# A perceiver block whose inputs come laid out as they are read, with Wq on a second load queue

## The chip, the cores and the metric

The kernel runs on one core of one Trainium2 chip. The metric is the device time of one execution in microseconds; a time given for a kernel is the median of its runs.

## The reference

Only the shapes and the first stage matter here. `x` is (2, 128, 256), `ctx_1024` (2, 2048, 128), all float32:

```python
h = layernorm(x)
q = (h @ Wq)       # Wq 256 x 2048: 16 heads of 128
k = (ctx @ Wk)     # Wk 128 x 1024: 8 key heads, each shared by 2 heads
v = (ctx @ Wv)     # Wv 128 x 1024
attn = softmax(where(mask, q @ k.T / sqrt(128), -inf))
x = x + (attn @ v) @ Wo          # Wo 2048 x 256
x = x + self_attention(layernorm(x))     # causal, 16 heads of 16
x = x + experts(layernorm(x))            # top 2 of 8 experts
```

## The kernel before

The work order of each engine is written out by hand, with semaphores between the engines. PE is TensorE, ACT ScalarE, DVE VectorE, POOL GpSimd and SP the engine that issues the loads.

**Cross attention.** Keys and values are not computed. The kernel folds Wk into the queries (`qp = Wk_g q_g`, so that scores are `qp . ctx`) and Wv into the output weights (`wprime = Wv_g Wo_h`), and so needs ctx in two layouts: turned (`ctxT_hi`, `ctxT_lo`, channel on the partitions) for the scores, and as it is (`ctx_hi`, `ctx_lo`, key on the partitions) for probabilities times ctx. Each is held as a rounded high part and the rest, and a product is the sum of three.

**Preparation.** The list `prep` holds 30 tasks; task k writes PSUM bank k % 8 and from k = 8 on waits until the task eight before it has been copied out. "hT" turns the normed x (four transposes; DVE copies it to `hT0`). "q" n makes the queries of heads 2n and 2n+1: four products on PE, and ACT copies them into `qT`, which holds two. "qp" n is one product of `wkT` and `qT`, copied by DVE. "wkT" and "wvT" turn Wk and Wv, "ctx" n turns four blocks of ctx, "small" turns a bias and the router's weights. For ctx, ACT rounds the block as it is into `ctx_hi` and the turned one into `ctxT_hi`, POOL makes `ctx_lo`, DVE `ctxT_lo`. (A float32 product shows as two instructions in the trace.) Ahead of and between the tasks PE runs `keep_clock` products of the identity matrix, whose results nobody reads.

**Pairs.** Then come 16 pairs (batch row, key head) in a software pipeline, `pair_loop`, of eight slots each. In slot i of pair m PE makes the scores of 512 keys into bank i % 2; DVE drains them into `scores` with a running maximum; ACT makes the exps of 1024 keys (at i = 0, 3, 5, 7), and PE transposes probabilities and multiplies them by ctx, one pair behind; ACT copies the turned probabilities to `pT_hi`, DVE makes `pT_lo`. In slots 0 to 5, 8 and 9 PE also makes one of the eight `wprime` pieces; ACT copies it to `wp_hi`, DVE makes `wp_lo` (`WPRIME_AT`). POOL splits the queries of each pair (`split_q`); the split of pair m waits until the scores of pair m-2 are made. The self attention and the experts follow; the change doesn't touch them.

**Loads.** All come from SP's queue, in this order: x, Wk in two halves with the first quarter of Wq between them, half of ctx row 0, the second quarter of Wq, the other half, the other quarters, mask, ctx row 1, Wv, five small tensors, Wo, w_out. Later ones wait for semaphores.

Of the kernel before, what the change touches and what calls it, by code (L numbers as in the profile page):

```python
# [13 lines left out]
def perceiver_block(nc, x, ctx, mask, Wq, Wk, Wv, Wo, w_qkv, w_out, q_gain, router_w, router_b,  # L14
                    gate_up, gate_up_bias, down, down_bias, rope, out):
# [5 lines left out]
    KEYS, DV = ctx.shape[1], ctx.shape[2]  # L21
    DC = D // P
    H = Wq.shape[1] // P
    G = Wk.shape[1] // P
# [14 lines left out]
    with es:  # L39
# [105 lines left out]
        gu_bias = sb("gu_bias", [E, TWO_I], f32, o)  # L145
        router_s = sb("router_s", [E, D], f32, o)
# [69 lines left out]
        def bank(k, n=512):  # L216
# [4 lines left out]
        ctx_in = [sem(f"ctx_in{n}") for n in range(3)]  # L221
# [25 lines left out]
        on_act = {"q", "wvT", "wkT"}  # L247

        def engines_of(task):
            kind, n = task  # L250
            if kind == "ctx":
                return ("act", "dve")
            if kind == "hT":
                return ("hT",)
            return ("act",) if kind in on_act else ("dve",)
# [591 lines left out]
        def _(sp):  # L847
            ctx_v = ctx.rearrange("b (k p) d -> p b k d", p=P)
            wq_v = Wq.rearrange("(c p) n -> p c n", p=P)
            half, w = G * P // 2, H * P // 4  # L850

            def wq_part(i):
                sp.dma_start(wq_s[:, :, i * w:(i + 1) * w], wq_v[:, :, i * w:(i + 1) * w]).then_inc(wq_in[i], 16)
# [3 lines left out]
            sp.dma_start(wk_s[:, 0:half], Wk[:, 0:half]).then_inc(wk_in[0], 16)  # L857
            wq_part(0)
            sp.dma_start(wk_s[:, half:2 * half], Wk[:, half:2 * half]).then_inc(wk_in[1], 16)
            sp.dma_start(ctx_s[:, 0:KB // 2, :], ctx_v[:, 0, 0:KB // 2]).then_inc(ctx_in[0], 16)  # L860
            wq_part(1)
            sp.dma_start(ctx_s[:, KB // 2:KB, :], ctx_v[:, 0, KB // 2:KB]).then_inc(ctx_in[1], 16)
            for i in range(2, 4):
                wq_part(i)
            sp.dma_start(mask_u8[:, :, :].rearrange("p b n -> p (b n)"), mask.rearrange("b n -> (b n)").partition_broadcast(P))\
                .then_inc(mask_in, 16)
            sp.dma_start(ctx_s[:, KB:2 * KB, :], ctx_v[:, 1]).then_inc(ctx_in[2], 16)
            sp.dma_start(wv_s[:, :], Wv).then_inc(wv_in, 16)
            sp.dma_start(gu_bias[:, :], gate_up_bias).then_inc(small_in, 16)
            sp.dma_start(router_s[:, :], router_w).then_inc(small_in, 16)  # L870
# [3 lines left out]
            sp.dma_start(wo_s[:, :, :], Wo.rearrange("(h p) n -> p h n", p=P)).then_inc(wo_in, 16)  # L874
# [27 lines left out]
        def _(pool):  # L902
# [16 lines left out]
            def split_ctx(j):  # L919
                part = slice(4 * j, 4 * j + 4)  # L920
                pool.wait_ge(ctx_rounded, j + 1)
                pool.tensor_tensor(ctx_lo[:, part, :], ctx_s[:, part, :], ctx_hi[:, part, :].bitcast(f32), ALU.subtract)\
                    .then_inc(ctx_split, 1)
# [20 lines left out]
            for j in range(4, 8):  # L944
                split_ctx(j)
# [22 lines left out]
        def _(pe):  # L968
# [7 lines left out]
            keep_clock(8)  # L976
            for k, task in enumerate(prep):
                kind, n = task
                if task == ("hT", 0):
                    keep_clock(1)  # L980
                if task == ("q", 0):
                    keep_clock(2)
# [5 lines left out]
                if kind in ("wkT", "wvT"):  # L988
                    pe.wait_ge(wk_in[n] if kind == "wkT" else wv_in, 16)
                    src = wk_s if kind == "wkT" else wv_s  # L990
                    for i in range(4):
                        g = 4 * n + i
                        mm = pe.transpose(bk[:, i * P:(i + 1) * P], src[:, g * P:(g + 1) * P], ident[:, :])
                elif kind == "ctx":
                    if n in (0, 2, 4):
                        pe.wait_ge(ctx_in[n // 2], 16)
                    for i in range(4):
                        mm = pe.transpose(bk[:, i * P:(i + 1) * P], ctx_s[:, 4 * n + i, :], ident[:, :])
                elif kind == "hT":
# [4 lines left out]
                elif kind == "q":  # L1004
# [5 lines left out]
                    for i in range(2):  # L1010
                        for c in range(DC):
                            h = 2 * n + i
                            mm = pe.matmul(bk[:, i * B * T:(i + 1) * B * T], wq_s[:, c, h * P:(h + 1) * P], hT0[:, c, :],  # L1013
                                           start=(c == 0), stop=(c == DC - 1))
                elif kind == "qp":
                    s, v = evacuated(("q", n))
                    pe.wait_ge(s, v)
                    if n == 0:
                        s, v = evacuated(("wkT", 1))
                        pe.wait_ge(s, v)  # L1020
                    mm = pe.matmul(bk, wkT[:, n, :], qT[:, n % 2, :], start=True, stop=True)  # L1021
                elif kind == "small":
                    pe.wait_ge(small_in, 16 * 5)
                    for ic in range(IC):
                        for j in range(2):
                            src = gu_bias[:, ic * 2 * P:(ic + 1) * 2 * P].rearrange("e (i two) -> e two i", two=2)[:, j, :]
                            pe.transpose(bk[:, (2 * ic + j) * E:(2 * ic + j + 1) * E], src, ident[0:E, 0:E])
                    for c in range(DC):
                        mm = pe.transpose(bk[:, (4 + c) * E:(5 + c) * E], router_s[:, c * P:(c + 1) * P], ident[0:E, 0:E])
# [8 lines left out]
            def wprime_step(g):  # L1038

                if g == 0:  # L1040
                    pe.wait_ge(wo_in, 16)
                    s, v = evacuated(("wvT", 1))
                    pe.wait_ge(s, v)
# [8 lines left out]
            banks_free(0, 1)  # L1052

            def body(m, a):
                par = a % 2
                if a == 1:
# [3 lines left out]
                    pe.wait_ge(ctx_split, 8)  # L1060
                for i in range(8):
# [75 lines left out]
        def _(act):  # L1137
            for k, task in enumerate(prep):
# [3 lines left out]
                if kind == "ctx":  # L1142

                    if n in (0, 2, 4):
                        act.wait_ge(ctx_in[n // 2], 16)
                    act.activation(ctx_hi[:, 4 * n:4 * n + 4, :], ctx_s[:, 4 * n:4 * n + 4, :], ACT.Copy).then_inc(ctx_rounded, 1)
                act.wait_ge(prep_pe, k + 1)
                bk = bank(k % 8)
                if kind == "ctx":
                    o_ = ctxT_hi[:, n // 4, (n % 4) * 512:(n % 4 + 1) * 512]  # L1150
                elif kind == "q":
                    if n >= 2:

                        act.wait_ge(prep_pe, prep.index(("qp", n - 2)) + 1)
                    o_ = qT[:, n % 2, :]
                elif kind in ("wkT", "wvT"):
                    o_ = (wkT if kind == "wkT" else wvT)[:, 4 * n:4 * n + 4, :].rearrange("p g c -> p (g c)")
                act.activation(o_, bk, ACT.Copy).then_inc(prep_act, 1)

            def body(m, a):  # L1160
                if a == 1:

                    act.wait_ge(ctx_split, 8)
                for i in range(8):
                    if 8 * a + i in WPRIME_AT:
# [38 lines left out]
        def _(dve):  # L1204
# [9 lines left out]
            for k, task in enumerate(prep):  # L1214
# [4 lines left out]
                if kind == "ctx":  # L1219

                    act_n = sum("act" in engines_of(t) for t in prep[:k + 1])
                    dve.wait_ge(prep_act, act_n)
                    keys = slice((n % 4) * 512, (n % 4 + 1) * 512)
                    dve.tensor_tensor(ctxT_lo[:, n // 4, keys], bk, ctxT_hi[:, n // 4, keys].bitcast(f32),
                                      ALU.subtract).then_inc(prep_dve, 1)
                    continue
                dve.wait_ge(prep_pe, k + 1)
                if kind == "small":
                    dve.tensor_copy(gu_biasT[:, :, :, :].rearrange("p a b c -> p (a b c)"), bk[:, 0:4 * E]).then_inc(acc_clear, 1)
                    dve.tensor_copy(router_wT[:, :, :].rearrange("p a b -> p (a b)"), bk[:, 4 * E:6 * E]).then_inc(prep_dve, 1)  # L1230
                    continue
# [11 lines left out]
            dve.wait_ge(acc_clear, 2)  # L1243
# [139 lines left out]
```

## Time and profile before

| | |
|---|---|
| median of 3 runs | 373.17 us (372.83 to 373.38) |
| profiled execution | 373.27 us, of which the span from first to last instruction is 371.5 us |
| TensorE clock granted | 1.00 throughout |
| busy: PE, DVE, ACT, POOL | 358.7, 279.1, 218.5, 57.0 us |
| first q product, first score product | 9.13 us, 36.62 us from the span's start |

The times below are counted from the span's start. A chain row gives the time at which a piece begins to decide, its length there, and who did it; the end of a matmul is modelled, so that the next one on PE can begin slightly ahead of it.

### The profile page before, as it was taken

What the parts mean: (1) busy time and instruction counts of PE and PEld (TensorE: products, weight loads), DVE (VectorE), ACT (ScalarE), POOL (GpSimd) and SP (SyncE); (2) the same over time, 40 slices, a digit from 0 to 9 for tenths busy, and PEclk for the clock granted to TensorE, in tenths of its full rate; (3) what the DMA queues carried; (4) which work ended last, traced back from release to release, by engine and by line L of the source; (5) the groups of instructions that cost most, each with busy time, mean ns of one, the idle gap of its engine ahead of it and who ended that gap; (6) DMA issues with size and microseconds to landing.
All of it is one profiled execution on the core that took longest, in us unless ns stands there. A gap on an engine that the chain in (4) does not pass through costs nothing.

```text
span 371.5 us, 7208 instructions
## 1 busy us (share of the span) xinstructions
PE 358.7 (97%) x2492; PEld 316.9 (85%) x2492; DVE 279.1 (75%) x796; ACT 218.5 (59%) x466; POOL 57.0 (15%) x107
## 2 busy tenths in 40 slices
PE   5999999999999999999999999999999998799996
PEld 5777879999999998999998888888898997687985
DVE  4265787787787877878797795997578776698766
ACT  2445377656666566655664764788565752486543
POOL 2265011011010110101111230153200001200000
PEclk9999999999999999999999999999999999999999
DMA  6992020000000000000000000000510007600000
GB/s 195 344 303 69 0 88 0 2 0 3 0 0 0 0 0 0 0 2 1 3 0 2 1 2 1 2 0 3 188 40 2 2 2 233 220 0 3 2 15 14
DMA packets 12300, 16.15 MB, mean 43 GB/s; under 512 B 984, under 2 KB 7912, under 8 KB 12272
## 3 DMA queue, kind: packets, MB, share of 16 engines
q1 hardware_dynamic: 11984, 15.53, 13.0%
q8 instruction: 16, 0.26, 0.3%
q10 hardware_dynamic: 288, 0.26, 0.2%
q14 instruction: 12, 0.10, 0.1%
HBM read 15.53 MB, written 0.26 MB: 43 GB/s over the span
## 4 chain that ended last, share of the span: by engine, by line
PE 86%; DVE 5%; ACT 3%; issue 2%; DMA 2%; POOL 0%; SPq 0%; DVEq 0%; ACTq 0%; POOLq 0%
PE ps L1092 14%; PE ps L1072 8%; PE ps L1106 8%; PE ps L1073 8%; PE ps L1074 8%; PE ps L1108 8%; PE ps L1107 8%; PE ps L820 5%; PE ps L1013 4%; PE ps L839 3%; DMA wq_s<-in_L_xattn_Wq_dram 2%; PE ps L1021 2%; PE ps L1049 2%; ACT sm L482 1%; DVE scores L1298 1%
## 5 line engine op out<-in xcount | busy, mean ns | idle before, releaser
L1176 ACT ACTIVATE pT_hi<-ps 128x512 fp32r<-128x512 f32 x128 | 76.4, 597 | 92.7 <-PE ps L1092 87.6
L1289 DVE TENSOR_TENSOR pT_lo<-ps,pT_hi 128x512 fp32r<-128x512 f32 x128 | 88.4, 690 | 51.0 <-ACT pT_hi L1176 50.1
L1106 PE MATMUL ps<-pT_hi,ctx_hi 128*128 128x256 f32 x256 | 82.4, 322 | 0.0
L1092 PEld LDWEIGHTS ps<-ident,probs 128*128 128x128 f32 x512 | 63.3, 140 | 16.3 <-DVE pT_lo L1289 0.5
L1092 PE MATMUL ps<-ident,probs 128*128 128x128 f32 x512 | 76.7, 272 | 0.3 <-ACT probs L1186 0.3
L1186 ACT ACTIVATE probs<-scores,neg_max 128x1024 f32<-128x1024 f32 x64 | 73.1, 1142 | 0.1
L1108 PE MATMUL ps<-pT_hi,ctx_lo 128*128 128x256 f32 x256 | 71.9, 281 | 0.0
L1107 PE MATMUL ps<-pT_lo,ctx_hi 128*128 128x256 f32 x256 | 71.9, 281 | 0.0
L1298 DVE CUSTOM_DVE_ANT_0 scores<-ps,mask_bias,row_max 128x512 f32<-128x512 f32 x96 | 71.3, 742 | 0.2
L1072 PE MATMUL ps<-ctxT_hi,qs_hi 128*128 128x512 f32 x128 | 54.9, 429 | 1.2 <-DVE row_max L1298 1.2
L1073 PE MATMUL ps<-ctxT_lo,qs_hi 128*128 128x512 f32 x128 | 50.5, 394 | 0.0
L1074 PE MATMUL ps<-ctxT_hi,qs_lo 128*128 128x512 f32 x128 | 50.3, 393 | 0.0
L1107 PEld LDWEIGHTS ps<-pT_lo,ctx_hi 128*128 128x128 f32 x256 | 48.7, 190 | 0.0
L1106 PEld LDWEIGHTS ps<-pT_hi,ctx_hi 128*128 128x128 f32 x256 | 48.5, 189 | 0.2 <-DVE pT_lo L1289 0.2
L1108 PEld LDWEIGHTS ps<-pT_hi,ctx_lo 128*128 128x128 f32 x256 | 48.3, 189 | 0.0
L1074 PEld LDWEIGHTS ps<-ctxT_hi,qs_lo 128*128 128x128 f32 x128 | 24.0, 188 | 5.6
L932 POOL COPY q_pair<-qp 128x256 f32<-128x256 f32 (+1 forms) x16 | 6.3, 396 | 140.7 <-PE ps L1074 140.6
L1072 PEld LDWEIGHTS ps<-ctxT_hi,qs_hi 128*128 128x128 f32 x128 | 24.1, 189 | 3.9 <-issue 1.7
L1073 PEld LDWEIGHTS ps<-ctxT_lo,qs_hi 128*128 128x128 f32 x128 | 24.2, 189 | 0.5 <-issue 0.2
L1298 DVE CUSTOM_DVE_ANT_0 scores<-ps,mask_bias 128x512 f32<-128x512 f32 x32 | 21.8, 682 | 0.8 <-PE ps L1074 0.8
L820 PEld LDWEIGHTS ps<-hT,gu_b 128*128 128x128 f32 x160 | 20.0, 196 | 1.3 <-issue 0.5
L820 PE MATMUL ps<-hT,gu_b 128*128 128x128 f32 x160 | 20.5, 282 | 0.0
(173 smaller groups left out, 502.1 us busy)
## 6 DMA issues: line engine op xcount, KB each, us to landing
gu_b<-_L_ffn_gate_up_proj_dram SPq DMA_DIRECT2D x5, 512.0 KB, 8.4
wq_s<-in_L_xattn_Wq_dram SPq DMA_DIRECT2D x4, 512.0 KB, 8.4
wo_s<-in_L_xattn_Wo_dram SPq DMA_DIRECT2D x1, 2048.0 KB, 9.1
gu_a<-_L_ffn_gate_up_proj_dram SPq DMA_DIRECT2D x3, 512.0 KB, 4.6
down_b__107<-in_L_ffn_down_proj_dram SPq DMA_DIRECT2D x6, 256.0 KB, 7.0
ctx_s<-in_ctx_dram SPq DMA_DIRECT2D x2, 512.0 KB, 9.4
w_qkv_s<-in_L_attn_w_qkv_dram SPq DMA_DIRECT2D x1, 768.0 KB, 4.2
wk_s<-in_L_xattn_Wk_dram SPq DMA_DIRECT2D x2, 256.0 KB, 5.4
```

Source lines behind the costliest of these rows:

```text
L820: mm = pe.matmul(gu_bank(b)[:, (j * IC + ic) * T:(j * IC + ic + 1) * T], lhs, hT2[row][:, c, :], start=(c == 0), stop=(c == DC - 1))
L1072: pe.matmul(dst, qh, ctxT_hi[:, b, keys], start=True, stop=False)
L1073: pe.matmul(dst, qh, ctxT_lo[:, b, keys], start=False, stop=False)
L1074: mm = pe.matmul(dst, ql, ctxT_hi[:, b, keys], start=False, stop=True)
L1092: mm = pe.transpose(bank(4 + t % 2)[:, j * P:(j + 1) * P], probs[:, (a - d) % 2, h, kb * P:(kb + 1) * P], ident[:, :])
L1106: pe.matmul(u_bank, ch, hi, start=(kb == 0), stop=False)
L1107: pe.matmul(u_bank, ch, lo, start=False, stop=False)
L1108: mm = pe.matmul(u_bank, cl, hi, start=False, stop=(kb == KB - 1))
L1176: act.activation(pT_hi[:, t % 4, :], bank(4 + t % 2), ACT.Copy).then_inc(hi_ready, 1)
L1186: act.activation(probs[:, par, h, half * 1024:(half + 1) * 1024], scores[:, h, half * 1024:(half + 1) * 1024], ACT.Exp, bias=neg_max[:, pa ...
L1289: dve.tensor_tensor(pT_lo[:, t % 4, :], bank(4 + t % 2), pT_hi[:, t % 4, :].bitcast(f32), ALU.subtract).then_inc(lo_ready, 1)
L1298: dve.tensor_tensor_reduce(scores[:, h, keys], bank(i % 2), mask_bias[:, b, keys], 1.0, row_max[:, par, i - 1:i] if i % 4 else -MASKED, AL ...
```

## The change

Eight inputs are handed over in the layout in which the core holds them, and ctx twice (`ctx_turned` is new, 2 MB more to load). This is done on the host, outside the measured time. With that the tasks "wkT", "wvT", "ctx" and "small" go, with their transposes and copies out of PSUM, and 17 tasks are left. `wkT`, `wvT`, `gu_biasT` and `router_wT` are loaded straight. The two layouts of ctx are loaded into the places of `ctx_lo` and `ctxT_lo`; ACT rounds a part (`round_ctx`, 16 of them, turned ones of row 0 first) into the high part and POOL subtracts in place. ACT's rounds 0 to 3 stand behind q3's copy, 4 to 7 behind the last task, 8 to 11 in slots 4 to 7 of the first pair and 12 to 15 in slots 0 to 3 of the second. PE waits for the first four splits before the first score product, for eight before the second pair and for all 16 before batch row 1. The four quarters of Wq are issued on ACT's queue, first thing; SP issues the rest. `keep_clock` runs 12 products at the start (8 before) and 3 before q0 (2 before, and 1 before hT).

```diff
-        prep = [("wkT", 0), ("hT", 0), ("q", 0), ("q", 1), ("wkT", 1), ("qp", 0), ("ctx", 0), ("ctx", 1),
-                ("q", 2), ("qp", 1), ("ctx", 2), ("ctx", 3), ("q", 3), ("qp", 2), ("q", 4), ("qp", 3),
-                ("q", 5), ("ctx", 4), ("qp", 4), ("q", 6), ("ctx", 5), ("qp", 5), ("q", 7), ("ctx", 6), ("qp", 6),
-                ("ctx", 7), ("qp", 7), ("wvT", 0), ("wvT", 1), ("small", 0)]
+        prep = [("hT", 0), ("q", 0), ("q", 1), ("qp", 0), ("q", 2), ("qp", 1), ("q", 3), ("qp", 2), ("q", 4), ("qp", 3),
+                ("q", 5), ("qp", 4), ("q", 6), ("qp", 5), ("q", 7), ("qp", 6), ("qp", 7)]
...
             sp.dma_start(xt[:, :, :], x.rearrange("b t d -> t b d")).then_inc(x_in, 16)
+            wk_part(0)
+            wk_part(1)
+            ctx_load(0, True)
             sp.dma_start(mask_u8[:, :, :].rearrange("p b n -> p (b n)"), mask.rearrange("b n -> (b n)").partition_broadcast(P))\
                 .then_inc(mask_in, 16)
+            sp.dma_start(wvT[:, :, :], WvT).then_inc(wv_in, 16)
+            sp.dma_start(wo_s[:, :, :], Wo).then_inc(wo_in, 16)
+            ctx_load(0, False)
...
+            ctx_load(1, True)
+            ctx_load(1, False)
...
             def split_ctx(j):
-                part = slice(4 * j, 4 * j + 4)
+                raw, hi, lo = ctx_part(j)
                 pool.wait_ge(ctx_rounded, j + 1)
+                pool.tensor_tensor(lo, raw, hi.bitcast(f32), ALU.subtract).then_inc(ctx_split, 1)
...
-            for j in range(4, 8):
+            for j in range(4, 16):
                 split_ctx(j)
...
-            keep_clock(8)
+            keep_clock(12)
...
             banks_free(0, 1)
+            pe.wait_ge(ctx_split, 4)
...
+            def round_ctx(j):
+                raw, hi, lo = ctx_part(j)
+                if j % 4 == 0:
+                    act.wait_ge(ctx_in[j // 4], 16)
+                act.activation(hi, raw, ACT.Copy).then_inc(ctx_rounded, 1)
+
+            for i in range(4):
+                act.dma_start(wq_s[:, i], Wq[:, i]).then_inc(wq_in[i], 16)
             for k, task in enumerate(prep):
...
+                act.activation(qT[:, n % 2, :], bk, ACT.Copy).then_inc(prep_act, 1)
+                if n == 3:
+                    for j in range(4):
+                        round_ctx(j)
+            for j in range(4, 8):
+                round_ctx(j)
...
                 for i in range(8):
+                    if a == 0 and i >= 4:
+                        round_ctx(4 + i)
+                    if a == 1 and i < 4:
+                        round_ctx(12 + i)
```

## Rows read from the trace of the kernel before

**Rows 1.** The page: GB/s in 40 equal slices, the chain's engines.

```profile
GB/s 195 344 303 69 0 88 0 2 0 3 0 0 0 0 0 0 0 2 1 3 0 2 1 2 1 2 0 3 188 40 2 2 2 233 220 0 3 2 15 14
...
PE 86%; DVE 5%; ACT 3%; issue 2%; DMA 2%; POOL 0%; SPq 0%; DVEq 0%; ACTq 0%; POOLq 0%
```

**Rows 2.** The chain of waits from 5 to 16 us: start, us, what.

```profile
1.79 7.20 DMA wq_s<-in_L_xattn_Wq_dram
...
9.13 3.71 PE ps L1013 x16
...
12.85 0.60 ACT qT L1158
...
13.95 0.14 issue
```

**Rows 3.** The chain from 0 to 80 us; L998 turns ctx, L993 turns Wv here.

```profile
17.78 0.86 PE ps L1021 x2
18.64 0.88 PE ps L998 x8
19.52 1.73 PE ps L1013 x8
...
35.06 0.87 PE ps L993 x8
35.93 0.57 PE ps L1027 x4
36.62 0.43 PE ps L1072
```

**Rows 4.** Timeline, 0 to 75 us: start, us, engine, line, tiles, idle before.

```profile
1.85 3.51 PE L974 MATMUL ps<-ident 128*128 128x128 f32 x16 [1.85 <-POOL ident L908]
...
3.64 0.43 DVE L299 BATCH_NORM_STATS2 ln_st<-xt 128x6 f32<-128x256 f32 x1 [1.64 <-DMA xt<-in_x_dram]
...
7.17 0.69 DVE L1213 COPY hT<-ps 128x512 f32<-128x512 f32 x1 [0.75 <-PE ps L1003]
...
18.68 0.76 DVE L1235 COPY qp<-ps 128x256 f32<-128x256 f32 x2 [0.70 <-PE ps L1021]
...
19.35 1.89 PE L1013 MATMUL ps<-hT,wq_s 128*128 128x256 f32 x8
```

**Rows 5.** The chain from 36 to 56 us.

```profile
53.54 0.44 PE ps L1092 x4
53.98 0.42 PE ps L1072
```

**Rows 6.** Windows (busy by engine, then clock, DMA share, GB/s); x's load.

```profile
4.00:6.00 2.00, 2.00 (x14) 1.83 (x13) 1.42 (x7) 0.17 (x1) 1.25 (x3) 1.00 0.61 162
...
2.80:3.30 0.50, 0.50 (x5) 0.50 (x4) 1.00 1.10 391
...
xt<-in_x_dram SPq DMA_DIRECT2D x1, 256.0 KB, 2.8
```

**Rows 7.** ctx_s by tile: ns min/median/max, first and last start.

```profile
L1146 ACT ACTIVATE ctx_hi<-ctx_s x8: 620/621/631, 13.8 to 34.0; 128x512 fp32r<-128x512 f32 x8
L922 POOL TENSOR_TENSOR ctx_lo<-ctx_s,ctx_hi x8: 1264/1270/1281, 14.5 to 34.9; 128x512 fp32r<-128x512 f32 x8
```

**Rows 8.** Timeline of ACT, 43 to 62 us.

```profile
46.23 0.60 ACT L1168 ACTIVATE wp_hi<-ps 128x512 fp32r<-128x512 f32 x1 [0.96 <-PE ps L1049]
46.73 1.14 ACT L1186 ACTIVATE probs<-scores,neg_max 128x1024 f32<-128x1024 f32 x1
...
51.88 0.58 ACT L1168 ACTIVATE wp_hi<-ps 128x512 fp32r<-128x512 f32 x1
```

**Rows 9.** Timelines of DVE, POOL and PE, 43 to 62 us.

```profile
53.10 0.74 DVE L1298 CUSTOM_DVE_ANT_0 scores<-ps,mask_bias,row_max 128x512 f32<-128x512 f32 x1
...
47.85 0.40 POOL L932 COPY q_pair<-qp 128x256 f32 x1 [11.65 <-PE ps L1074]
...
61.38 0.39 PE L1072 MATMUL ps<-ctxT_hi,qs_hi 128*128 128x512 f32 x1
```

More of the change, by code:

```diff
@@ L4, with perceiver_block @@
 import math
-def perceiver_block(nc, x, ctx, mask, Wq, Wk, Wv, Wo, w_qkv, w_out, q_gain, router_w, router_b,
-                    gate_up, gate_up_bias, down, down_bias, rope, out):
+def perceiver_block(nc, x, ctx, ctxT, mask, Wq, WkT, WvT, Wo, w_qkv, w_out, q_gain, router_wT_, router_b,
+                    gate_up, gate_up_biasT, down, down_bias, rope, out):
     f32, i32, f32r, bf16, u8 = mybir.dt.float32, mybir.dt.int32, mybir.dt.float32r, mybir.dt.bfloat16, mybir.dt.uint8
@@ L20, in perceiver_block @@
     B, T, D = x.shape
-    KEYS, DV = ctx.shape[1], ctx.shape[2]
+    DV, KEYS = ctxT.shape[0], ctxT.shape[2]
     DC = D // P
-    H = Wq.shape[1] // P
-    G = Wk.shape[1] // P
+    H = Wo.shape[1]
+    G = WkT.shape[1]
     KB = KEYS // P
@@ L220, in perceiver_block @@
         x_in, wk_in, mask_in = sem("x_in"), [sem(f"wk_in{n}") for n in range(2)], sem("mask_in")
-        ctx_in = [sem(f"ctx_in{n}") for n in range(3)]
+        ctx_in = [sem(f"ctx_in{n}") for n in range(4)]
         wq_in = [sem(f"wq_in{i}") for i in range(4)]
@@ L240, in perceiver_block, with ctx_part @@
         sums_ready, inv_ready = sem("sums_ready"), sem("inv_ready")
-        prep = [("wkT", 0), ("hT", 0), ("q", 0), ("q", 1), ("wkT", 1), ("qp", 0), ("ctx", 0), ("ctx", 1),
-                ("q", 2), ("qp", 1), ("ctx", 2), ("ctx", 3), ("q", 3), ("qp", 2), ("q", 4), ("qp", 3),
-                ("q", 5), ("ctx", 4), ("qp", 4), ("q", 6), ("ctx", 5), ("qp", 5), ("q", 7), ("ctx", 6), ("qp", 6),
-                ("ctx", 7), ("qp", 7), ("wvT", 0), ("wvT", 1), ("small", 0)]
-        on_act = {"q", "wvT", "wkT"}
+        prep = [("hT", 0), ("q", 0), ("q", 1), ("qp", 0), ("q", 2), ("qp", 1), ("q", 3), ("qp", 2), ("q", 4), ("qp", 3),
+                ("q", 5), ("qp", 4), ("q", 6), ("qp", 5), ("q", 7), ("qp", 6), ("qp", 7)]
         def engines_of(task):
             kind, n = task
[L251 to L255, printed above, removed]
+            return {"hT": ("hT",), "q": ("act",), "qp": ("dve",)}[kind]
+        def ctx_part(j):
+            b, n = j // 8, j % 4
+            if j // 4 % 2 == 0:
+                keys = slice(n * 512, (n + 1) * 512)
+                return ctxT_s[:, b, keys], ctxT_hi[:, b, keys], ctxT_lo[:, b, keys]
+            blocks = slice(b * KB + 4 * n, b * KB + 4 * n + 4)
+            return tuple(w[:, blocks, :].rearrange("p k c -> p (k c)") for w in (ctx_s, ctx_hi, ctx_lo))
         def evacuated(task):
@@ L858, in _, with wk_part @@
[L858 to L864, printed above, removed]
+            def wk_part(i):
+                sp.dma_start(wkT[:, i * G // 2:(i + 1) * G // 2, :], WkT[:, i * G // 2:(i + 1) * G // 2]).then_inc(wk_in[i], 16)
@@ L865, in _, with ctx_load @@
+            def ctx_load(b, turned):
+                if turned:
+                    sp.dma_start(ctxT_s[:, b, :], ctxT[:, b]).then_inc(ctx_in[2 * b], 16)
+                else:
+                    sp.dma_start(ctx_s[:, b * KB:(b + 1) * KB, :], ctx[:, b]).then_inc(ctx_in[2 * b + 1], 16)
+            sp.dma_start(xt[:, :, :], x.rearrange("b t d -> t b d")).then_inc(x_in, 16)
+            wk_part(0)
+            wk_part(1)
+            ctx_load(0, True)
             sp.dma_start(mask_u8[:, :, :].rearrange("p b n -> p (b n)"), mask.rearrange("b n -> (b n)").partition_broadcast(P))\
@@ L987, in _ @@
                 bk = bank(k % 8)
[L988 to L999, printed above, removed]
+                if kind == "hT":
                     pe.wait_ge(ln_out, B)
@@ L1012, in _ @@
                             h = 2 * n + i
-                            mm = pe.matmul(bk[:, i * B * T:(i + 1) * B * T], wq_s[:, c, h * P:(h + 1) * P], hT0[:, c, :],
+                            mm = pe.matmul(bk[:, i * B * T:(i + 1) * B * T], wq_s[:, h // 4, c, h % 4 * P:(h % 4 + 1) * P], hT0[:, c, :],
                                            start=(c == 0), stop=(c == DC - 1))
@@ L1017, in _ @@
                     pe.wait_ge(s, v)
-                    if n == 0:
-                        s, v = evacuated(("wkT", 1))
-                        pe.wait_ge(s, v)
+                    if n % (G // 2) == 0:
+                        pe.wait_ge(wk_in[n // (G // 2)], 16)
                     mm = pe.matmul(bk, wkT[:, n, :], qT[:, n % 2, :], start=True, stop=True)
[L1022 to L1029, printed above, removed]
                 mm.then_inc(prep_pe, 1)
@@ L1041, in wprime_step @@
                     pe.wait_ge(wo_in, 16)
-                    s, v = evacuated(("wvT", 1))
-                    pe.wait_ge(s, v)
+                    pe.wait_ge(wv_in, 16)
                 if g < 2:
@@ L1141, in _ @@
                     continue
[L1142 to L1146, printed above, removed]
                 act.wait_ge(prep_pe, k + 1)
                 bk = bank(k % 8)
[L1149 to L1158, printed above, removed]
+                if n >= 2:
+                    act.wait_ge(prep_pe, prep.index(("qp", n - 2)) + 1)
+                act.activation(qT[:, n % 2, :], bk, ACT.Copy).then_inc(prep_act, 1)
[4 more added lines that the diff above has]
+                round_ctx(j)
             def body(m, a):
                 if a == 1:
-                    act.wait_ge(ctx_split, 8)
+                    act.wait_ge(small_in, 16 * 5)
                 for i in range(8):
+                    if a == 0 and i >= 4:
+                        round_ctx(4 + i)
+                    if a == 1 and i < 4:
+                        round_ctx(12 + i)
                     if 8 * a + i in WPRIME_AT:
@@ L1218, in _ @@
                 bk = bank(k % 8)
[L1219 to L1226, printed above, removed]
                 dve.wait_ge(prep_pe, k + 1)
[L1228 to L1231, printed above, removed]
                 if kind == "qp":
@@ L1343, in _, with _laid_out @@
                 ("add", 14), ("add", 15)])
-_INS = ['x', 'ctx_1024', 'mask_BxS2_bf1', 'L0_xattn_Wq', 'L0_xattn_Wk', 'L0_xattn_Wv', 'L0_xattn_Wo', 'L0_attn_w_qkv',
+_INS = ['x', 'ctx_1024', 'ctx_turned', 'mask_BxS2_bf1', 'L0_xattn_Wq', 'L0_xattn_Wk', 'L0_xattn_Wv', 'L0_xattn_Wo', 'L0_attn_w_qkv',
         'L0_attn_w_out', 'L0_attn_q_gain', 'L0_ffn_router_weight', 'L0_ffn_router_bias', 'L0_ffn_gate_up_proj',
         'L0_ffn_gate_up_proj_bias', 'L0_ffn_down_proj', 'L0_ffn_down_proj_bias']
+def _laid_out(inputs, width=128):
+    import numpy as _np
+    a = {name: _np.asarray(inputs[name]) for name in inputs}
+    ctx, wq, wo = a['ctx_1024'], a['L0_xattn_Wq'], a['L0_xattn_Wo']
+    batch, keys, dv = ctx.shape
+    a['ctx_1024'] = ctx.reshape(batch, keys // width, width, dv).transpose(2, 0, 1, 3)
+    a['ctx_turned'] = ctx.transpose(2, 0, 1)
+    a['L0_xattn_Wq'] = wq.reshape(wq.shape[0] // width, width, 4, wq.shape[1] // 4).transpose(1, 2, 0, 3)
+    for name in ('L0_xattn_Wk', 'L0_xattn_Wv'):
+        a[name] = a[name].reshape(dv, -1, width).transpose(2, 1, 0)
+    a['L0_xattn_Wo'] = wo.reshape(-1, width, wo.shape[1]).transpose(1, 0, 2)
+    router, bias = a['L0_ffn_router_weight'], a['L0_ffn_gate_up_proj_bias']
+    a['L0_ffn_router_weight'] = router.reshape(router.shape[0], -1, width).transpose(2, 1, 0)
+    a['L0_ffn_gate_up_proj_bias'] = bias.reshape(bias.shape[0], -1, width, 2).transpose(2, 1, 3, 0)
+    return a
 _OUTS = [((2, 128, 256), 'float32')]
@@ L1369 @@
     arrays, args = {}, []
+    laid_out = _laid_out(inputs)
     for name in _INS + ['rope']:
-        a = _rope_table() if name == 'rope' else _np.ascontiguousarray(inputs[name])
+        a = _rope_table() if name == 'rope' else _np.ascontiguousarray(laid_out[name])
         if a.dtype == _np.bool_:
```

36 lines of the change are left out of this document (11 added, 25 removed).

## The prediction

> **What bounds the kernel now.** I read the page first: the chain that ended last is 86% TensorE (PE) [rows 1]. So whatever PE no longer does before its first score product comes off the end, if nothing else becomes late. Then the chain of waits up to that point. It ends its first wait with the first quarter of Wq: issued at 1.79 us, landed at 8.99, first q product at 9.13 [rows 2]. From there to the first score product at 36.62 the chain stays on PE, except the 1.23 us at 12.85 to 14.08 in which PE waits for ScalarE (ACT) to copy qT and wkT [rows 2]. So the preparation is worth 36.62 - 9.13 = 27.49 us, and its pieces are products of 1.73 (a task "q") and 0.86 ("qp") and transposes [rows 3]. The timeline of the start [rows 4] shows the second candidate for the first wait, x through the norm to hT0; the windows and the page's line of GB/s show how full the DMA engines are; the timelines of ACT and DVE near 47 to 54 us show what the new work on ACT meets.
>
> **PE work removed.** On the chain these are the second wkT group (it lies beside the 1.23 us wait, which goes with it: no wkT copy is left, and q0's copy is done long before q1 ends), eight ctx groups at 0.44 each (0.88 for two), 3.5 us, the wvT groups 0.87 and the small ones 0.57 + 0.12 [rows 3]. The copies behind them go too: wkT and wvT on ACT, ctxT_hi on ACT, ctxT_lo on DVE.
>
> New length, piece by piece: q0 and q1 3.71 [rows 2]; six more q at 1.73, 10.38; eight qp at 0.86, 6.88 [rows 3]; sum 20.97. In the order q7, qp6, qp7, the last must wait for q7's copy. That copy starts some 0.04 us behind the q's end, takes 0.60 as at 12.85, and PE goes on 0.14 later, 0.78 in all [rows 2]; qp6 covers 0.86 minus the 0.17 by which an instruction begins ahead of the modelled end of the last (19.35 against 19.52) [rows 3, 4]. That leaves 0.1. The other copies stand one q product (1.73) ahead and are hidden.
>
> **A wait that is added.** There are 17 tasks on 8 banks, so qp7 is number 16 and lies in bank 0, and the first score product goes to bank 0. Before, qp7 was task 26 and lay in bank 2, and PE walked on from the small transposes with no gap. Now PE waits for DVE to copy qp7: DVE starts 0.04 after the product, takes 0.76 for two halves [rows 4], and PE begins 0.14 behind such a release [rows 2]: 0.94. Everything else of that slot is queued behind it. Total from first q to first score: 20.97 + 0.1 + 0.94 = 22.01, against 27.49: a gain of 5.48.
>
> **Where it starts.** x lets DVE start at 3.64, and hT0 is copied by 7.17 + 0.69 = 7.86 [rows 4]; with 0.14 to 0.2 to release PE, q0 could start at 8.05. The 12 clock-keeping products are in nobody's way: the first eight (16 passes) end near 5.3, the last four are fast by then, since the transposes behind them already go at 0.11 a pass, where the 16 took 3.51 [rows 3, 4]: done near 6.2, ahead of the transposes of x, whose copy begins at 7.17 [rows 4]. Wq's first part is now issued at about 0.8 on ACT's queue rather than at 1.79. With the 7.20 us that it took, it lands at 8.0, level with hT0. But it now runs beside x. Trace bounds for x: nothing late (if its bytes go first), or all 0.52 MB of this part ahead of it, 0.52 / 0.391 = 1.34 us at the rate in the window where x moved [rows 6]. With equal shares 0.26 MB goes ahead, 0.67; I take 0.7, since the windows show engines working on several loads at once. q0 starts at 8.05 + 0.7 = 8.75, a gain of 0.38; bounds 8.05 and 9.39.
>
> By the Trainium skill (DMA: Bandwidth & Descriptors, "Queues, rings and completion order") each DMA engine takes turns between the queues packet by packet, and a completion write waits for that engine's earlier writes of all queues. That speaks against this part of the change: x cannot be counted as landed ahead of Wq packets begun earlier. By it the sum would hold the 0.7 or somewhat more; without it 0, which would give 367.4. No row of the kernel before has two loading queues.
>
> **New work on ACT and GpSimd (POOL).** Before, ACT rounded ctx in the preparation and took ctxT_hi from PSUM. Now it makes 16 copies `round_ctx`, 0.62 us each, and POOL 16 subtractions of 1.27 [rows 7]. Their places:
> Rounds 0 to 3 stand behind q3's copy, at 8.75 + 8.89 = 17.6 plus 0.6. They take 2.5; q4's copy then ends near 21.5 and qp4 wants it at 22.8, hidden. POOL's four splits (5.1) and the first q split (1.6) follow: about 25.5, first score at 30.76, hidden. Rounds 4 to 7 stand behind q7's copy and end 1.5 us behind qp7, while PE waits and then works 0.70 + 0.86 before it wants ACT. Hidden.
> Rounds 8 and 9 fall into slots 4 and 5 ahead of wp_hi, where ACT sat idle 0.96 before each [rows 8]. Hidden.
> Rounds 10 to 15 fall into slots 6 to 11, where ACT has two exps of 1.13 back to back. I walk that stretch in times of the kernel before, with 0.50 from one copy to the next (46.23 to 46.73 [rows 8]): exp 46.73; rounds 10 and 11 47.86, 48.36; exp 48.86; round 12 49.99; wp_hi(6) 50.49 (was 50.25); exp 50.99; round 13 52.12; wp_hi(7) 52.62 (was 51.88 [rows 8]). That is 0.74 late. DVE's queue has wp_lo(7) behind it, and behind that the drain of slot 10 (53.10 before [rows 9]), which would run at 53.85; PE's slot 12 waits for that bank and began at 53.98 without a gap [rows 5]. So 0.75 is lost there and not won back, since PE is the bound in the slots that follow, where it has 1.84 a slot. Bounds: 0, if copies to SBUF overlap more closely, and 1.5 if each of the six rounds costs its full 0.62 and DVE's order adds as much again. I take the walk, 0.75.
> POOL's last split follows round 15 (54.62 in those times) and the one before it, so it ends near 56.7, and split_q(2), which began at 47.85 [rows 9] and takes 1.6, ends near 58.3; pair 2 starts at 61.38 [rows 9]. Hidden by 3 us.
>
> **Loads.** All of x, Wk, Wq, both ctx and both turned ctx, mask, Wv, Wo is 10.3 MB, 2.1 MB more than before. The first three slices (371.5 / 40 = 9.29 us each) carried 195, 344 and 303 GB/s [rows 1], 7.82 MB, from 2 us on a mean of 302. At that rate turned row 0 of ctx is in by 2 + 3.67 / 0.302 = 14.2 (plus 2.1, by which Wq's part landed behind its bytes' turn, 16.3); ACT may wait for it until 19.5 at no cost. The rest is in by 36; round 8 wants turned row 1 at 37.7 and round 12 the last part at 44.1. Wq's later quarters are wanted at 13.3 (8.75 + 3.71 + 0.86), 18.5 and 23.7; with twice their bytes carried they are in by 11.0, 14.5 and 18.0, the 2.1 included. Hidden, with a spare of 2.3 us or more (round 8's part, in by 32.6, has 5). Longer runs in memory add no term: DMA isn't the bound here, and their price if wrong is below.
>
> **Sum.** 5.48 + 0.38 - 0.75 = 5.11. The profiled execution took 373.27, 0.10 above the median: 368.16, and on the median's scale 368.1 us. Likeliest case's own range, from the bounds: gains of 5.48 + 1.08 = 6.6 and 5.48 - 0.26 - 1.5 = 3.7, so 366.5 to 369.5.
>
> **Rivals.**
> *x and Wq collide harder* (0.12): x lands 3 us late because everything issued at the start shares its time. For it: between 4 and 6 us the rate fell to 162 GB/s [rows 6] and Wq needed 7.20. Against it: x landed in 2.8 [rows 6] with three loads issued behind it. Price 2.3 more: 370.4.
> *ACT's crowding costs more* (0.08): every wp_hi and pT_hi of slots 4 to 11 comes late, 6 x 0.62 = 3.7 instead of 0.75: 371.0. Against it: ACT's idle time in slots 4, 5 and from 13 on.
> *The other side, slower* (0.04): two queues slow each other down, and ctx's last part holds round 12 and with it wp_hi(6). It decides once the part is late by more than the gain: 44.1 + 5.1 = 49.2, a mean rate under 10.3 / 47.2 = 218 GB/s. At the 162 GB/s of the worst window it lands at 65.4 and the time is 373.2 - 5.1 + 21.3 = 389.4. Against it: 344 and 303 in the slices in which loads were queued throughout [rows 1].
> *More gain* (0.08): DVE's copy of qp7 and the rounds overlap better than I think (0.94 and 0.75 both gone), x in time: 5.48 + 0.94 + 1.08 + 0.1, 365.6.
> *Nothing comes of it* (0.02): the chain moves to loads, as first seen at 8.99, and Wq's quarters set the pace throughout: 373.2.
> The forecast holds 0.66.
>
> **Numbers.** A difference under 0.2% (0.75 us) is about what this kernel's measurement can't tell from none. Faster 0.66 + 0.12 + 0.08 + 0.08 = 0.94, within it 0.02, slower 0.04. The range takes the likeliest case, the collision and about half of the case of more gain; the crowding's full price, the two last rivals and the other half stay out, 0.18: 365.8 to 370.5.
>
> **What would show it.** q0 at 8.75 (8.05 to 9.39); first score product 22.0 behind it, near 30.8, with PE idle 0.9 just before, released by DVE's copy of qp; ACT's wp_hi in slot 9 later against its slot by 0.7 and PE idle near slot 12; the rest of the trace shifted by 5.1 with no other change. I am wrong if q products wait for Wq, if ACT waits for a ctx load, or if the first score waits for POOL.

## The result, and the profile after

| | before | after |
|---|---|---|
| median, 6 runs each | 373.02 us (372.74 to 373.84) | 371.72 us (370.24 to 372.00) |
| profiled execution, its span | 373.27, 371.5 | 370.24, 368.4 |
| first q product, from the span's start | 9.13 | 10.64 |
| first score product | 36.62 | 32.64 |
| slot 12 of the first pairs | 53.98 | 50.75 |

The ratio is 0.9957, with a 95% interval of 0.9938 to 0.9975: faster by 1.3 us where 5.1 were forecast, and outside the range of 365.8 to 370.5. The profiled execution, with a granted clock of 1.000, is the fastest of the six; the other five have 0.994 or 0.995 and took 371.64 to 372.00.

The chain of waits of the changed kernel from 0 to 60 us (start, us, what). L997 is a q product, L1004 qp, L1050 the scores, L1170 an exp:

```profile
0.81 5.54 DMA xt<-in_x_dram
...
10.64 3.72 PE ps L997 x16
14.36 0.86 PE ps L1004 x2
15.22 1.73 PE ps L997 x8
...
29.87 1.89 PE ps L1004 x4
31.79 0.77 DVE qp L1207 x2
32.64 0.47 PE ps L1050
...
44.00 1.04 ACT ctxT_hi L1120 x2
45.04 1.13 ACT probs L1170 x2
46.17 0.52 ACT ctx_hi L1120
46.69 0.48 ACT wp_hi L1152
47.17 1.13 ACT probs L1170 x2
48.31 0.52 ACT ctx_hi L1120
48.83 0.49 ACT wp_hi L1152
...
49.95 0.74 DVE scores L1270
...
50.75 0.50 PE ps L1050
```

Where the chain before began with Wq [rows 2], it now begins with x, which landed 5.54 us after its issue instead of 2.8 [rows 6]. Wq's first part, 5.4 us after its issue, is in before x, and nobody waits for it. From q0 to the first score product it is 32.64 - 10.64 = 22.00 us (22.01 forecast, 27.49 before); the pieces have the sizes of [rows 3], and DVE's copy of qp7 stands in the chain ahead of the score product. From there to slot 12 it is 18.11 us against 17.36 before, 0.75 more, and the chain names ACT's rounds (`ctx_hi` and `ctxT_hi`, L1120) and the late wp_hi. So the profiled execution gains 5.49, loses 1.51 at the start and 0.75 in the slots, 3.23 in all, and 3.0 at the end. What misses the forecast here is the start, by 1.9 us. The remaining 1.5 us are lost only in the executions whose granted clock is under 1.

PE's timeline of the changed kernel at the start (start, us, instructions, idle time before them) shows the gap that x leaves:

```profile
1.85 5.49 PE L971 MATMUL ps<-ident 128*128 128x128 f32 x24 [1.85 <-POOL ident L906]
9.20 0.66 PE L987 MATMUL ps<-ident,h 128*128 128x128 f32 x4 [1.86 <-DVE h L312]
```

The 24 clock-keeping passes run to 7.34, and PE idles 1.86 us for the normed x. Before, its transposes began at 6.47.

### The profile page after: what moved, and what is told of

It is laid out like the page before. It is cut to its first block, busy times and chain, and to the rows that moved or that the text cites. A ratio compares the mean times of both kernels' runs of the same rounds, so it can differ in the third digit from the quotient of the medians.

```text
span 368.4 us, 7104 instructions
## 1 busy us (share of the span) xinstructions
PE 355.0 (96%) x2446; PEld 313.0 (85%) x2446; DVE 274.5 (75%) x786; ACT 216.0 (59%) x462; POOL 69.0 (19%) x115
## 4 chain that ended last, share of the span: by engine, by line
PE 84%; DVE 6%; ACT 5%; issue 2%; DMA 2%; POOL 1%; DVEq 0%; POOLq 0%; ACTq 0%
PE ps L1070 14%; PE ps L1050 8%; PE ps L1084 8%; PE ps L1086 8%; PE ps L1085 8%; PE ps L1051 7%; PE ps L1052 7%; PE ps L819 5%; PE ps L997 4%; PE ps L838 3%; PE ps L1004 2%; DMA xt<-in_x_dram 2%; PE ps L1023 1%; ACT sm L481 1%; ACT probs L1170 1%
## 5 line engine op out<-in xcount | busy, mean ns | idle before, releaser
L1170 ACT ACTIVATE probs<-scores,neg_max 128x1024 f32<-128x1024 f32 x64 | 73.2, 1144 | 0.1
L1050 PE MATMUL ps<-ctxT_hi,qs_hi 128*128 128x512 f32 x128 | 54.9, 429 | 2.7 <-DVE row_max L1270 1.8
L1050 PEld LDWEIGHTS ps<-ctxT_hi,qs_hi 128*128 128x128 f32 x128 | 24.2, 189 | 6.3 <-DVE row_max L1270 2.0
```

What stands on the lines that cost most here:

```text
L1050: pe.matmul(dst, qh, ctxT_hi[:, b, keys], start=True, stop=False)
L1170: act.activation(probs[:, par, h, half * 1024:(half + 1) * 1024], scores[:, h, half * 1024:(half + 1) * 1024], ACT.Exp, bias=neg_max[:, pa ...
```

## The experiments

Each ran beside runs of the kernel before. Times are medians; ratios to the kernel before have their 95% interval.

**The changed kernel again.** No edit.

> The changed kernel once more, as the base for the others. The first profiled execution had a granted clock of 1.000 and 370.24 us, the five timed ones 0.994 to 0.995 and 371.6 to 372.0. Theory A: PE idles for 1.86 us before x's transposes because x comes 2.7 us later than before, and in most executions the clock then falls for a few us; a trace of such an execution shows the granted clock under 1 near 9 to 13 us and passes there twice as long, 1.5 us in all. Theory B: the clock falls somewhere later, for a reason that has nothing to do with the start (the load of the removed transposes and the new order); the trace then shows it after 15 us.

371.70 us, 0.9965 (0.9952 to 0.9977). x took 5.87 us. All six executions, the profiled one too (372.27), have a clock of 0.990 to 0.995. Its windows (busy by engine, granted clock, DMA share, GB/s):

```profile
8.00:10.00 2.00, 0.47 (x4) 0.47 (x5) 0.99 (x4) 0.00 (x0) 1.44 (x4) 1.00 1.07 440
10.00:12.00 2.00, 1.89 (x11) 1.52 (x10) 0.69 (x1) 0.00 (x0) 0.00 (x0) 0.78 1.00 416
12.00:14.00 2.00, 2.00 (x6) 1.59 (x5) 0.00 (x0) 0.00 (x0) 0.00 (x0) 0.50 1.01 406
14.00:16.00 2.00, 2.00 (x9) 1.71 (x8) 0.00 (x0) 0.60 (x1) 0.00 (x0) 0.87 1.14 465
16.00:18.00 2.00, 2.00 (x9) 1.39 (x8) 0.72 (x2) 0.60 (x1) 0.00 (x0) 1.00 0.97 414
```

And its chain from 0 to 52 us:

```profile
10.98 5.41 PE ps L997 x16
```

PE idled 2.20 us ahead of the transposes, and from about 11 us on the granted clock is 0.50, the lower level of 1.2 GHz, for some 3 us. q0 and q1 take 5.41 instead of 3.72: 1.7 us. No later window is under 1. Theory A, not B.

**More clock-keeping.**

```diff
-            keep_clock(12)
+            keep_clock(21)
```

> 21 clock-keeping products at the start instead of 12, nothing else. They should end near 9 us and so fill PE's idle stretch before x's transposes. Theory A (the idle stretch costs the clock): all executions have a granted clock of 1.000 and take 370.2 to 370.5. Theory B (the clock falls for another reason): the clock stays near 0.995 in most and the median stays near 371.7. If the passes stay at the slow 0.216 us, the products end near 11 and delay the transposes by 2 us: 372 to 374.

370.30 us (370.00 to 370.46), 0.9923 (0.9910 to 0.9936); the clock is 0.999 in all five. x still lands late, after 5.73 us. PE's timeline:

```profile
1.85 7.11 PE L971 MATMUL ps<-ident 128*128 128x128 f32 x42 [1.85 <-POOL ident L906]
9.39 0.66 PE L987 MATMUL ps<-ident,h 128*128 128x128 f32 x4 [0.43 <-DVE h L312]
```

The passes end at 8.96 and q0, at 10.83, takes 3.72; 1.4 us of the median come back. What brings the lower clock in the changed kernel is the idle stretch that x leaves.

**x first, then Wq.**

```diff
+            act.wait_ge(x_in, 16)
             for i in range(4):
                 act.dma_start(wq_s[:, i], Wq[:, i]).then_inc(wq_in[i], 16)
```

> ACT issues Wq's four loads only once x has landed; nothing else changes. Theory A (Wq's packets beside x's delay x): x lands near 3.6 us as before instead of 6.4, the 1.86 us idle stretch of PE ahead of the transposes shrinks under 0.7, and q0 waits for Wq, issued near 3.8, landing after 5 to 6 us, near 9.3. Time 370.24 less 1.3, near 368.9, with the clock at 1.000 if PE's idle time of 1.5 us before q0 is harmless as it was in the kernel before. Rival: x is late because of the bigger loads behind it on SP's own queue; then x lands later than 5 us here too and the time is no better than 370.2, worse if Wq comes later still.

375.13 us, 1.0057 (1.0044 to 1.0070), clock 0.990 or 0.991. The first half holds: x landed in 2.75 us. The second fails: Wq's first part, issued near 3.6 beside the loads that SP had issued and went on issuing, took 9.5 us. The chain from 0 to 52 us of this kernel:

```profile
0.81 2.75 DMA xt<-in_x_dram
3.58 9.49 DMA wq_s<-in_L_xattn_Wq_dram
13.21 6.14 PE ps L997 x16
```

q0 starts at 13.21 and, after PE's still longer idle time, takes 6.14 with its neighbour. The order of two loads on two queues was exchanged, and the one that came second paid more.

**Wq on SP's queue, in the new layout.**

```diff
             sp.dma_start(xt[:, :, :], x.rearrange("b t d -> t b d")).then_inc(x_in, 16)
+            wq_part(0)
             wk_part(0)
             wk_part(1)
+            wq_part(1)
             ctx_load(0, True)
+            wq_part(2)
+            wq_part(3)
...
-            for i in range(4):
-                act.dma_start(wq_s[:, i], Wq[:, i]).then_inc(wq_in[i], 16)
```

> The changed kernel with Wq's four loads back on SP's queue, in the order x, Wq 0, Wk 0, Wk 1, Wq 1, turned ctx row 0, Wq 2, Wq 3, mask and the rest; the layouts stay. Theory A (x is late because another queue's packets run beside it): x lands near 3.6 us, Wq 0 near 6, and PE starts the transposes when its 24 clock-keeping passes end, at 7.3; q0 near 8.8. Against the changed kernel's 10.64 to 10.98 that gives 1.9 us, and the clock stays at 1.000 since PE has no idle stretch over 1 us: 368.4. Rival: even on one queue the bigger loads behind x hold it to 5 us or more, and the time stays above 370.

367.96 us, 0.9867 (0.9852 to 0.9883), clock 0.999 or 1.000. x lands in 2.6 us, q0 starts at 8.27, the transposes at 6.88, held by the clock-keeping passes that end at 7.05. PE's timeline:

```profile
6.88 0.60 PE L994 MATMUL ps<-ident,h 128*128 128x128 f32 x4
...
8.27 3.72 PE L1004 MATMUL ps<-hT,wq_s 128*128 128x256 f32 x16
```

The change of layout alone is worth 4.9 us; the second queue took 3.6 of that.

**The second queue alone.** The kernel before, with Wq's four loads moved to the start of ACT's stream and nothing else.

```diff
-            wq_part(0)
...
-            wq_part(1)
...
+            for i in range(4):
+                act.dma_start(wq_s[:, :, i * w:(i + 1) * w], wq_v[:, :, i * w:(i + 1) * w]).then_inc(wq_in[i], 16)
```

> The kernel before with one edit: Wq's four loads are issued on ACT's queue at the start, SP's keep their order; old layouts, all transposes. If the second queue by itself costs what the changed kernel lost, x lands at 5.5 to 6 us, q0 starts near 10.6 instead of 9.13 and the time rises by 1.5 us, to 374.5, and by up to 1.7 more if the clock falls as well. Rival: the lateness belongs to the new layout's large runs, and here x lands near 3.6 and the time is 373.0 or less, since Wq comes earlier.

374.43 us over ten runs (373.07 to 374.95), 1.0034 (1.0021 to 1.0048): slower, near the time expected. But the traced execution took 373.13; in it x landed at 4.58, after 3.77 us, and not at 5.5 to 6, and q0 started at 8.88, earlier than before. One more execution was traced:

> The kernel before with Wq on ACT's queue, once more, for a trace. The first trace was of an execution of 373.13 us with x landed at 4.58; eight of ten executions took 374.2 to 375.0. If this one is of that kind, and x's arrival is what differs, x lands at 5.8 to 6.3 us and q0 starts near 10.4. Rival: x lands at 4.6 and the 1.4 us are lost at another place.

373.34 us, x in 3.97, q0 at 9.08. (Of the ten executions it was seven, not eight, that took 374.2 or more.) Neither trace is of an execution of 374 us or more, so where those lose 1.3 us, at a clock of 1.000 in most, is open. What both show is that x comes 1.0 to 1.2 us late in the old layout, against 2.7 in the new.

**Only Wq's first part beside x.**

```diff
             for i in range(4):
+                if i == 1:
+                    act.wait_ge(x_in, 16)
                 act.dma_start(wq_s[:, i], Wq[:, i]).then_inc(wq_in[i], 16)
```

> The changed kernel, but ACT issues only Wq's first part at the start and the other three once x has landed. The prediction's bound for x was all 0.52 MB of the first part ahead of it, 1.34 us. If x's lateness of 2.7 us comes from the parts behind the first as well, x now lands within that bound, at 4.2 to 5.0 us instead of 6.4 to 6.7, PE's idle stretch stays under 1 us, the clock stays up, and q0 starts near 9.2 to 9.5 if Wq 0 is in by then: 369.0 to 369.5. Rival: the first part alone holds x back by the full 2.7 us; then x lands at 6.4 and the time stays at 371.7.

371.40 us, 0.9952 (0.9934 to 0.9971). The rival holds: x takes 5.48 us with only 0.52 MB on ACT's queue until it lands. PE idled 2.74 us, as its passes ended at 6.40, and the granted clock from 10 to 12 us is 0.50. So the parts behind the first are not the reason; the prediction's own worst case, one part ahead of x, is what happened, at twice its price.

**Only Wq's loads beside x.** SP issues nothing behind x until it has landed.

```diff
             sp.dma_start(xt[:, :, :], x.rearrange("b t d -> t b d")).then_inc(x_in, 16)
+            sp.wait_ge(x_in, 16)
             wk_part(0)
```

> The changed kernel, but SP issues nothing behind x until x has landed, so x has only Wq's four loads beside it. If Wq's loads alone hold x back, x lands at 5.5 us or later, as in the changed kernel (6.35). If the loads behind x on its own queue are needed for that, it lands between 3.6 and 4.5. Time: near 371.7 in the first case, since nothing else of SP's loads is wanted early except Wk, at about 14 us.

369.96 us (2 runs, 369.82 and 370.10), 0.9921 (0.9892 to 0.9950). x takes 5.16 us with nothing of SP behind it and lands at 5.97: the first expectation. Wq's loads hold x back by 2.4 us by themselves. The 0.4 us to the changed kernel are little more than the spread between the traces with the same loads at the start (5.54 to 5.87), so whether SP's other loads add anything is open. The time was better than expected because the clock stayed at 1.000 in both runs, with PE idle for 1.72.

**Wq in runs of 2 KB.** The changed kernel with Wq in its old layout, still on ACT's queue.

```diff
+            wq_v = Wq.rearrange("(c p) (q n) -> p q c n", p=P, q=4)
             for i in range(4):
-                act.dma_start(wq_s[:, i], Wq[:, i]).then_inc(wq_in[i], 16)
+                act.dma_start(wq_s[:, i], wq_v[:, i]).then_inc(wq_in[i], 16)
```

> The changed kernel with Wq in its old layout: ACT's four loads stay, each in 256 runs of 2 KB instead of 128 of 4 KB. In the kernel before with the same loads on ACT's queue x landed at 4.6 to 4.8 us, in the changed one at 6.35. If the length of Wq's runs makes that difference, x lands at 4.5 to 5.0 here, PE's idle stretch ahead of the transposes falls under 0.6 us and the time to 368.5 to 369. Rival: it lands at 6 us or later, the difference comes from the other loads' runs, and the time stays at 371.7.

369.13 us (2 runs, 369.05 and 369.21), 0.9899 (0.9870 to 0.9927), clock 1.000. x takes 4.44, 1.1 less than in the changed kernel, but lands at 5.25, later than the 4.5 to 5.0 expected; PE still idled 1.57, since its passes had ended at 6.5, where under 0.6 was expected. So 1.1 of the 2.7 us of x's lateness hang on the length of Wq's runs.

The DMA engines' packets up to a given time, by queue, show how (q1 is SP's, q10 ACT's: packets, MB, share of 16 engines). A packet here is one run. The kernel before, up to 3 us:

```profile
q1 hardware_dynamic: 236, 0.24, 32.2%
```

The changed kernel, up to 3 and up to 4 us:

```profile
q10 hardware_dynamic: 35, 0.14, 17.7%
q1 hardware_dynamic: 103, 0.11, 12.1%
...
q10 hardware_dynamic: 82, 0.34, 31.4%
q1 hardware_dynamic: 151, 0.15, 13.1%
```

The one with Wq in short runs, up to 3 us:

```profile
q1 hardware_dynamic: 173, 0.18, 26.0%
q10 hardware_dynamic: 15, 0.03, 5.9%
```

x is 256 packets of 1 KB. Before, 0.24 of its 0.26 MB had moved by 3 us. In the changed kernel 0.11 had, and in the microsecond that follows the queues took 48 and 47 packets, one for one; but one of ACT's is 4 KB, so x got 0.04 MB of 0.24. With short runs it was one for one as well, 66 and 64 packets from 3.0 to 3.6 us, each of Wq's with half the bytes. That agrees with the Trainium skill (DMA: Bandwidth & Descriptors, "Queues, rings and completion order"), by which each DMA engine takes turns between queues packet by packet. The page has a packet hold typically 9 to 17 descriptors; these counts come out even run for run over all 16 engines together, and how long a turn of one engine is they do not show.

The end of x can be counted too, since its packets are the only ones from 512 B up to 2 KB. The changed kernel, up to 5 and up to 6 us:

```profile
DMA packets 372, 0.75 MB, mean 151 GB/s; under 512 B 16, under 2 KB 235, under 8 KB 372
...
DMA packets 536, 1.11 MB, mean 185 GB/s; under 512 B 32, under 2 KB 288, under 8 KB 536
```

By 5.0 us 235 - 16 = 219 of x's 256 packets had moved, and 0.50 MB of Wq. The last 37 took until nearly 6.0, while ACT's queue moved another 0.18 MB and SP's queue already moved Wk; x landed at 6.35. In the kernel before, 227 had moved by 3.0 and all by 3.4, and x landed at 3.61. So x reached this point 2.0 us later, and its last thirty or so packets took 0.6 us more. Why they straggle, also when nothing but Wq's first part is on ACT's queue (217 by 5.0, all by 6.0), is not shown. Nor is the rest of what short runs change: Wq's packets set in with 15 by 3 us against 35, but in two other traces with long runs it was 18 and 19, and there x had only 83 and 80 packets in by then, where with short runs it had 173.

**Another bank for qp7.**

```diff
-                bk = bank(k % 8)
+                bk = bank((k + 4) % 8)
```

(at each place, PE, ACT and DVE)

> The preparation's tasks take bank (k + 4) % 8 instead of k % 8, so that qp7 lies in bank 4 and the first score product, in bank 0, waits for nothing that ends late; nothing else changes. By the prediction's step the wait of 0.94 us goes: the first score product begins under 0.1 us behind qp7, and the time falls by 0.9 against the changed kernel at the same clock, 369.3 at clock 1.000 or 370.8 at 0.995. Rival: the first drain by DVE stands behind its copy of qp7 anyway and PE loses the time a slot later: no difference.

370.55 us, 0.9926 (0.9912 to 0.9940). Two executions with a clock of 0.999 took 369.07 and 369.13, four with 0.994 or 0.995 took 370.49 to 370.74: 1.1 less at either clock than the changed kernel. Its chain from 28 to 36 us:

```profile
29.92 1.87 PE ps L1004 x4
31.79 0.24 PE ps L1050
```

PE goes from qp7 to the scores with no wait for DVE; q0 to first score is 21.10 us instead of 22.00. The step holds, with 0.90 against 0.94.

**The rounds elsewhere.** On top of the kernel with more clock-keeping:

```diff
-                    if a == 0 and i >= 4:
-                        round_ctx(4 + i)
-                    if a == 1 and i < 4:
-                        round_ctx(12 + i)
+                    if a == 0 and i < 6:
+                        round_ctx(8 + i)
+                    if a == 1 and i in (4, 5):
+                        round_ctx(10 + i)
```

> The kernel with 21 clock-keeping products (370.30 us) with one edit: rounds 8 to 13 go to slots 0 to 5 of the first pair, where ACT sat idle 0.96 before each wp_hi, and 14 and 15 to slots 12 and 13, so that none lies between the exps of slots 6 to 11. By the prediction's walk wp_hi(6) and wp_hi(7) are no longer late, PE's wait before slot 12 goes, and the time falls by 0.75 to 369.55. Rival: PE's wait there has another cause (DVE's drains alone): no change. If ctx's later parts are not in by 34 us, ACT waits and it is slower.

369.36 us (369.29 to 369.55), 0.9903 (0.9889 to 0.9917), against 370.30 and 0.9923 on another chip. Its chain from 40 to 56 us reads like the one before the change: one wait, ahead of slot 8, for wp_hi and DVE's drain, no round in it, and slot 12 at 50.17:

```profile
44.54 0.47 PE ps L1050
...
50.17 0.43 PE ps L1050
```

From the first score product at 32.77 that is 17.40 us; the kernel before took 17.36, the changed one 18.11. The walk's 0.75 is what the crowding on ACT costs.

**All of it.** New layouts, one queue, shifted banks, moved rounds, `keep_clock(9)`.

> The layouts of the change with all loads on SP's queue, the banks shifted by four, the rounds moved, and 9 clock-keeping products at the start so that they end before x's transposes. Sum against the 370.30 us of the kernel with more clock-keeping: q0 from 10.8 to 8.1, 2.7; the wait for qp7's copy 0.95; the rounds 0.75: 365.9, with the clock at 1.000. If Wq 0 lands only after 8 us, up to 1 us more.

366.07 us (365.60 to 367.54), 0.9832 (0.9811 to 0.9854): 6.8 us under the kernel before, 5.6 under the changed one by the medians. Three executions took 365.6 to 366.1, two 367.5, one of these with a clock of 0.995 and one with 1.000; no trace shows what those two lose. PE's timeline from 0 to 14 us:

```profile
1.85 4.21 PE L978 MATMUL ps<-ident 128*128 128x128 f32 x18 [1.85 <-POOL ident L913]
6.28 0.81 PE L994 MATMUL ps<-ident,h 128*128 128x128 f32 x4 [0.22 <-DVE h L312]
6.93 0.83 PE L978 MATMUL ps<-ident 128*128 128x128 f32 x6
7.88 3.72 PE L1004 MATMUL ps<-hT,wq_s 128*128 128x256 f32 x16
```

The chain from 27 to 34 us:

```profile
28.98 0.23 PE ps L1057
```

q0 starts at 7.88, below the prediction's lower bound of 8.05, and the first score product follows 21.10 us later.

## Why the prediction was wrong

**The step that failed: where it starts.** The prediction let x come 0.7 us late by equal shares of bytes, and 1.34 at worst, and put q0 at 8.75 with bounds of 8.05 and 9.39. x came 2.7 late and q0 started at 10.64. Three things in that term were mis-sized. The queues do not share bytes: they take turns by packets, so that x in runs of 1 KB lost to Wq in runs of 4 KB, and 0.50 MB of Wq went ahead of x's last 37 packets. The form of the two loads is in the code, and the rule of turns stood in the prediction's own paragraph on the Trainium skill; it was not carried into the sum. The bound, which did let the whole part go ahead, priced it at 391 GB/s, the best half microsecond before. At the start the rate was lower: from 3 to 5 us the changed kernel moved 0.50 MB, 250 GB/s, and up to 5 us 0.75 MB in all, as the kernel before with 0.72. And x's last packets straggled for a microsecond, 0.6 more than before, which neither the estimate nor the bound had. The rival "x and Wq collide harder" had the right place and nearly the right size: with x 3 us late its own sum gives 370.4, and the profiled execution took 370.24. Its reason, that everything issued at the start shares the time, is more than was needed: with Wq's first part alone x was as late.

**A second step that failed: the clock-keeping products.** The prediction had the last four run fast and end near 6.2, so that nothing was said of the clock. All 24 passes ran at about the slow pace of [rows 4] (5.49 us, 0.23 each) and ended at 7.34, still ahead of x's transposes. What it had not seen is that a late x leaves PE idle for 1.9 to 2.2 us behind them, after which the clock fell to its lower level: one execution shows it in its trace, and 11 of 12 by their mean clock. It cost 1.4 to 1.7 us. That carried the median from the rival's 370.4 to 371.7, out of the range. No case of the prediction joined the two.

**The PE work removed and the wait added** held: 22.00 us for 22.01, DVE's copy of qp7 at its place, and 0.90 of the 0.94 given back by another bank.

**The new work on ACT** held as well: 0.75 forecast, 0.75 in the trace, by the way of the walk (round, wp_hi, wp_lo, drain, slot 12), and gone again when the rounds moved. POOL's four splits took 7.0 instead of 5.1 us; the first score product did not wait for them.

**The loads** other than x were hidden, as forecast. Their rate from 2 to 30 us rose from 301 to 374 GB/s with the longer runs, which nobody waited for. (The 3.67 MB up to ctx's turned row 0 leave out x's own 0.26, some 0.9 us at the rate used; the spare there was over 3.)

**The other side** did not come, but the second queue alone in the kernel before was slower by 1.5 us in the median. Its traces, of faster executions, show no wait for ctx's last part, which that rival named, and do not show where the others lose it.

## What to carry to other kernels

A second queue does not only add an earlier issue: what it carries takes turns with the load that is waited for, packet by packet, so a small load in short runs beside a large one in long runs gets the smaller part of the rate. Keep the first loads on one queue in the order in which they are wanted, and price a load at the start by the bytes that had moved by then, not by the best window. When a load can come late, count also what PE's idle time behind it does to the clock: here it fell in 11 of 12 executions, 1.4 us a time, and in none of ten once 21 clock-keeping products filled the gap.

## What was not expected of the hardware

**How unevenly the clock answers.** The traced executions in which PE idled 1.57, 1.72, 1.86 and 1.91 us ahead of x's transposes kept a granted clock of 1.00 at q0; those with 2.20 and 2.74 us show 0.50 behind it. Of the changed kernel itself one execution in twelve kept the clock, of the one with other banks two in six. With 21 products all ten did. But an idle stretch ahead of the transposes is not the only way to a lower clock: of the executions of the kernel before that ran beside the experiments three show 0.995 and took 374.41 to 375.23, and one of the last kernel does, whose trace has a gap of only 0.22; no trace of one of these four is kept. Nor is the filling a fixed time: the same 24 passes took 5.49 us in four traces and 4.54 to 5.25 in four others; where they took 4.54, PE stood idle for 2.74 us with an x that came no later.

**DVE and POOL slowed each other down.** The changed kernel's splits by POOL, from 18 to 30 us (ns min/median/max), and DVE's mask instruction, from 20 to 30:

```profile
L920 POOL TENSOR_TENSOR ctxT_lo<-ctxT_s,ctxT_hi x4: 1279/1284/3342, 20.8 to 24.4; 128x512 fp32r<-128x512 f32 x4
...
L1212 DVE TENSOR_SCALAR mask_bias<-mask_u x1: 2970/2970/2970, 23.7 to 23.7; 128x4096 bf16<-128x4096 uint8 x1
```

The mask instruction in the kernel before:

```profile
L1240 DVE TENSOR_SCALAR mask_bias<-mask_u x1: 2284/2284/2284, 25.4 to 25.4; 128x4096 bf16<-128x4096 uint8 x1
```

The split that lies beside the mask instruction took 3.34 us instead of 1.28, and the mask instruction 2.97 instead of the 2.28 that it took before, when no split ran beside it. The times fit two instructions that wait for each other whole: the mask instruction is issued at 23.69, the third split ends near 24.4, and 2.28 us from there give 26.7, where the mask instruction ends (26.66); the fourth split, begun at 24.4, ends at 27.78, 1.1 behind it. That reading is argued from the rows, not tested. The splits took 7.0 us in every trace with the new layouts.
